# A single-core transformer layer: reordered fill, edge columns from PSUM, a direct transposed inverse transform, and other PSUM banks at the end

**Trace summary.** How to read it: one execution, slowest core, us unless ns; L and a number is a source line. 1 busy time by engine, 2 the same in 40 slices (tenths; PEclk the granted TensorE clock), 3 DMA queues, 4 the chain that set the end, 5 groups by cost and what they waited for, 6 DMA issues and landing times.

```text
span 201.4 us, 4217 instructions
## 1 busy us (share of the span) xinstructions
PE 184.9 (92%) x1444; PEld 178.3 (89%) x1444; DVE 167.5 (83%) x389; ACT 115.7 (57%) x261; POOL 111.4 (55%) x119
## 2 busy tenths in 40 slices
PE   5799888886999999999999999999999996999990
PEld 5587677785999999999999999999999986998990
DVE  0649989998799789997999799979999799557853
ACT  2467474667056973599257925795459734861800
POOL 1178939999381756367455737283718344741211
PEclk9999999999999999999999999999999999999998
DMA  3994012000110005000500023000300030010101
GB/s 122 288 419 177 0 32 77 0 5 0 54 50 3 0 7 156 0 3 0 146 14 2 2 68 92 0 3 1 104 5 0 2 107 0 0 52 3 54 0 52
DMA packets 7130, 10.56 MB, mean 52 GB/s; under 512 B 707, under 2 KB 5062, under 8 KB 6854
## 3 DMA queue, kind: packets, MB, share of 16 engines
q1 hardware_dynamic: 7110, 10.31, 15.5%
HBM read 8.21 MB, written 2.10 MB: 51 GB/s over the span
## 4 chain that ended last, share of the span: by engine, by line
PE 66%; DVE 12%; POOL 8%; issue 6%; DMA 2%; ACT 2%; SPq 1%; POOLq 0%; DVEq 0%; ACTq 0%
PE bank L300 15%; PE bank L304 8%; PE bank L453 7%; PE bank L454 6%; PE bank L457 6%; PE bank L502 5%; PE bank L503 5%; PE bank L511 5%; POOL w_lo L1064 3%; POOL h_lo L1051 2%; DMA ssm<-ssmT_in 2%; DVE acc L762 2%; PE bank L445 1%; PE bank L425 1%; DVE MG L811 1%
## 5 line engine op out<-in xcount | busy, mean ns | idle before, releaser
L1058 POOL TENSOR_TENSOR rstd<-var_eps,mhalf 128x2 f32<-128x2 f32 x15 | 11.0, 735 | 54.9 <-DVE var_eps L861 54.9
L1051 POOL TENSOR_TENSOR h_lo<-h_f,h_hi 128x512 fp32r<-128x512 f32 x28 | 36.5, 1317 | 5.3 <-ACT h_hi L656 5.3
L654 ACT ACTIVATE h_f<-bank,cols 128x256 f32<-128x256 f32 x64 | 30.6, 485 | 9.2 <-PE bank L457 9.0
L453 PE MATMUL bank<-x1T_hi,w_hi 128*128 128x256 f32 x128 | 33.1, 284 | 1.9 <-DVE r L896 1.7
L454 PE MATMUL bank<-x1T_hi,w_lo 128*128 128x256 f32 x128 | 32.9, 282 | 0.0
L502 PE MATMUL bank<-w_hi,h_hi 128*128 128x256 f32 x128 | 31.9, 287 | 0.0
L503 PE MATMUL bank<-w_lo,h_hi 128*128 128x256 f32 x128 | 31.3, 282 | 0.0
L762 DVE SCALAR_TENSOR_TENSOR acc<-bank,cols,acc 128x255 f32<-128x255 f32 (+1 forms) x64 | 26.5, 472 | 1.6 <-ACT acc L603 1.6
L656 ACT ACTIVATE h_hi<-bank,cols 128x256 fp32r<-128x256 f32 x56 | 27.6, 493 | 0.0
L453 PEld LDWEIGHTS bank<-x1T_hi,w_hi 128*128 128x128 f32 x128 | 24.1, 188 | 2.3 <-issue 1.8
L457 PE MATMUL bank<-x1T_lo,w_hi 128*128 128x256 f32 x128 | 24.3, 281 | 0.0
(11 more groups left out here) (125 smaller groups left out, 502.8 us busy)
## 6 DMA issues: line engine op xcount, KB each, us to landing
x_f<-u_in SPq DMA_DIRECT2D x8, 256.0 KB, 3.0
w_f<-w_in SPq DMA_DIRECT2D x2, 1024.0 KB, 7.9
u_f<-uT_in SPq DMA_DIRECT2D x7, 256.0 KB, 3.3
out<-r SPq DMA_DIRECT2D x7, 256.0 KB, 3.3
wqkv_f<-wqkvT_in SPq DMA_DIRECT2D x3, 256.0 KB, 4.5
tables<-tables_in SPq DMA_DIRECT2D x1, 320.0 KB, 4.8
ssm<-ssmT_in SPq DMA_DIRECT2D x1, 256.0 KB
h_f<-uT_in SPq DMA_DIRECT2D x1, 256.0 KB, 5.5
```

Of the source, the lines that this page charges most:

```text
L453: pe.matmul(HID[g][:, j, :], w1_hi[:, fs[k]], x1T_hi[:, k, :], start=k == 0, stop=False)
L654: last = act.activation(h_f[:, g, j, :], HID[g][:, j, :], ACT.Gelu_apprx_tanh, bias=bias)
L1051: pool.tensor_tensor(h_lo[:, 2 * g:2 * g + 2, :], h_f[:, g, :, :], h_hi[:, 2 * g:2 * g + 2, :], ALU.subtract).then_inc(h_lo_done, 1)
```

**Old kernel.**

| | us |
|---|---|
| median of 3 runs (lowest to highest) | 205.3 (204.7 to 209.11) |
| profiled execution, its own time | 203.87 |
| profiled execution, its span | 201.4 |
| TensorE matmul busy | 184.9 (92%) |
| VectorE busy | 167.5 (83%) |
| ScalarE busy | 115.7 (57%) |
| GpSimd busy | 111.4 (55%) |
| granted TensorE clock, mean | 0.996 |

**Task.**

```python
q, k, v = (einsum('blh,eh->ble', u, W) + b for W, b in qkv)      # 256 x 256 weights
q, k = dwconv3(q, convq_w, convq_b), dwconv3(k, convk_w, convk_b) # 3 taps, causal (2 zeros ahead)
kv = k * v
y = irfft(rfft(kv, 512) * rfft(ssm_kernel, 512))[..., :256]
y = (y + kv * D_skip) * q
x1 = layernorm(u + einsum('blh,eh->ble', y, Wo) + bo)
h = gelu(x1 @ w1 + b1)                                            # 1024 hidden
out = layernorm(x1 + sigmoid(x1 @ router + rb) * (h @ w2 + b2)
                + x1)   # scatter-add onto the hidden states, then the outer residual
```

**Change tried.**

1. SyncE starts its semaphores (the list `started`) after its first nine loads are issued, not before.
2. TensorE's first matmuls read a tile of zeros that VectorE sets first of all; there are eight of them, not six.
3. Columns 0 and 1 of the accumulator are now made by VectorE straight from PSUM, with a bias of their own (`edge_columns`, two instructions for each convolution); ScalarE's first tap leaves them out, and `mend_edge` (one instruction for each) is gone.
4. For sequence 0, the inverse transform swaps its operands and writes the transposed form; the copy to `y` and the transposes are left out, and VectorE gates it at once, between the two shifted taps of sequence 1.
5. The weight splits stand in another order on ScalarE and GpSimd. GpSimd does the rests of the third projection weight and of the tables earlier, waits for both `z` of sequence 0 before the rests of `w1`, does three of four rests of `w2` before the products of sequence 1, and waits for `z_lo` of sequence 1 before the fourth.
6. On TensorE the first of the three projections of sequence 2 goes ahead of `forward32(1)`, the second ahead of the transposes of `x1` of sequence 0.
7. In the last two sequences the up projections write banks 5, 0, 1, 6, not 7, 0, 1, 5; the first no longer waits for `r2_ready` of the sequence before.

```diff
+        warm = sb("warm", [P, P])
-        edge = sb("edge", [P, 2, KD, PAD])
-        tap_sum = sb("tap_sum", [P, 2, KD])
+        edge = sb("edge", [P, 3, 2, KD])
         HID = [bank[7], bank[0], bank[1], bank[5]]
+        HID_LAST = [bank[5], bank[0], bank[1], bank[6]]
+        def hid(s, g):
+            return (HID if s < S - 2 else HID_LAST)[g]
...
         def _(sp):
-            for done, one in started:
-                sp.sem_inc(done, one)
             sp.dma_start(u_f[:, :, :], uT[0]).then_inc(ld_u, 16)
...
             sp.dma_start(u1_f, uT[1]).then_inc(ld_u1, 16)
+            for done, one in started:
+                sp.sem_inc(done, one)
...
             def inverse32(s):
+                pe.wait_ge(filt_set, 1)
                 pe.wait_ge(z_ready, 2 * s + 2)
-                for b in range(NT):
-                    for n in range(2):
-                        last = pe.matmul(Y[:, b, :], tables[:, (2 + n) * P:(3 + n) * P], z[:, n, b, :], start=n == 0, stop=n == 1)
+                for e in range(KD):
+                    for b in range(NT):
+                        for n in range(2):
+                            last = pe.matmul(YT[:, e, b * P:(b + 1) * P], z[:, n, b, e * P:(e + 1) * P],
+                                             tables[:, (2 + n) * P:(3 + n) * P], start=n == 0, stop=n == 1)
                 last.then_inc(y_ready, 1)
...
-                if g == 0:
+                if g == 0 and front:
                     pe.wait_ge(r2_ready, 2 * s + 1)
                 elif g == 3 and front:
                     pe.wait_ge(conv_step[0], 4 * (s + 2) + 4)
+                elif g == 3 and mid:
+                    pe.wait_ge(conv_step[1], 4 * S)
...
             def body(i, mid=True, front=True, load=True, first=False):
-                if front:
+                if first:
+                    project(i + 2, which=(1,))
+                elif front:
                     project(i + 2, which=(0,))
                 transpose_x1(i)
-                if front:
+                if first:
+                    project(i + 2, which=(2,))
+                elif front:
                     project(i + 2, which=(1, 2))
...
-            pe.wait_ge(ones_set, 2)
-            keep_warm(Y, 6)
+            pe.wait_ge(warm_set, 1)
+            keep_warm(Y, 8)
...
             inverse32(0)
             project32(1, 2, 0)
-            transpose_y(0)
             project32(1, 2, 1)
             attention_out32(0)
             transpose_kv(1)
+            project(2, which=(0,))
             forward32(1)
-            schedule(pe, body)
+            schedule(pe, body, start=1)
...
-                    act.activation(acc[:, m, e, :], projected(s, 2 * m, e), ACT.Identity, bias=tap_bias[:, 1 - m, e, 2:3],
+                    act.activation(acc[:, m, e, PAD:], projected(s, 2 * m, e)[:, PAD:], ACT.Identity, bias=tap_bias[:, 1 - m, e, 2:3],
...
             first_tap(0, 0)
             split_wqkv(0)
             split_wqkv(1)
+            split_wqkv(2)
+            split_weight(ld_tab, tab_hi[:, :], tables[:, 0:4 * P], tab_hi_done)
             act.wait_ge(filt_ready, 1)
...
-            split_wqkv(2)
-            split_weight(ld_tab, tab_hi[:, :], tables[:, 0:4 * P], tab_hi_done)
+            split_w1(0)
             first_tap(0, 1)
-            split_w1(0)
+            split_w1(1)
             first_tap(1, 0)
-            split_w1(1)
             split_u(2)
-            keep_y(0)
             split_w1(2)
             split_w1(3)
             split_weight(ld_wo, wo_hi[:, :], wo_f[:, :], wo_hi_done)
+            split_w2(0)
+            split_w2(1)
+            split_w2(2)
             first_tap(1, 1)
...
+            split_w2(3)
             keep_kvT(1)
-            for g in range(NG):
-                split_w2(g)
             norm1(0)
...
+            def edge_columns(s, m, e):
+                dve.wait_ge(tapped, 4 * s + 2 * m + (e + 1 if s == m == 0 else KD))
+                wcol = (C_KW, C_QW)[m] + 2 * KD + e
+                dve.scalar_tensor_tensor(out=acc[:, m, e, 0:PAD], in0=projected(s, 2 * m, e)[:, 0:PAD],
+                                         scalar=cols[:, wcol:wcol + 1], in1=tap_bias[:, 1 - m, e, 0:PAD],
+                                         op0=ALU.mult, op1=ALU.add).then_inc(edged[m], 1)
             def shifted(s, m, taps=(1, 0)):
                 for tap in taps:
+                    if tap == 1 and not s == m == 0:
+                        for e in range(KD):
+                            edge_columns(s, m, e)
...
-            def mend_edge(s, m):
-                dve.wait_ge(conv_step[m], 4 * s + 2)
-                a = acc[:, m, :, 0:PAD]
-                dve.tensor_tensor(a, a, edge[:, 1 - m, :, :], ALU.subtract).then_inc(edged[m], 1)
...
             filter_products(0, 1)
+            shifted(0, 1, taps=(1,))
             filter_sums(0, 0)
-            shifted(0, 1, taps=(1,))
             filter_sums(0, 1)
             shifted(0, 1, taps=(0,))
-            mend_edge(0, 1)
-            shifted(1, 0)
-            mend_edge(1, 0)
+            shifted(1, 0, taps=(1,))
             gate_y(0)
+            shifted(1, 0, taps=(0,))
             make_kv(1)
             shifted(1, 1)
-            mend_edge(1, 1)
             residual1(0)
...
             rest_wqkv(0)
             rest_wqkv(1)
+            rest_wqkv(2)
+            rest(tab_hi_done, tab_lo[:, :], tables[:, 0:4 * P], tab_hi[:, :], tab_lo_done)
             pool.wait_ge(ld_bo, 16)
             add_bo(0)
             add_products(0, 0)
             add_products(0, 1)
-            rest_wqkv(2)
-            rest(tab_hi_done, tab_lo[:, :], tables[:, 0:4 * P], tab_hi[:, :], tab_lo_done)
+            pool.wait_ge(z_ready, 2)
             rest_w1(0)
             rest_w1(1)
             split_u(2)
             rest_w1(2)
+            rest_w1(3)
+            rest(wo_hi_done, wo_lo[:, :], wo_f[:, :], wo_hi[:, :], wo_lo_done)
+            rest_w2(0)
+            rest_w2(1)
             deviation(0, 0, x1_ready, 0)
-            rest_w1(3)
+            rest_w2(2)
             add_products(1, 0)
             add_products(1, 1)
-            rest(wo_hi_done, wo_lo[:, :], wo_f[:, :], wo_hi[:, :], wo_lo_done)
-            for g in range(NG):
-                rest_w2(g)
+            pool.wait_ge(z_lo_done, 4)
+            rest_w2(3)
             add_bo(1)
             schedule(pool, body, start=1)
```

More of the change, by code:

```diff
@@ L152, in program @@
         b2_hi_done, b2_lo_done, b2_set = sem("b2_hi_done"), sem("b2_lo_done"), sem("b2_set")
-        sel_set = sem("sel_set")
+        sel_set, warm_set = sem("sel_set"), sem("warm_set")
         cols_set = sem("cols_set")
@@ L309, in keep_warm @@
                 for _ in range(count):
-                    pe.matmul(bank[:, 0, 0:P], sel_f[:, :], sel_f[:, :], start=True, stop=True)
+                    pe.matmul(bank[:, 0, 0:P], warm[:, :], warm[:, :], start=True, stop=True)
             def tab(n):
@@ L382, in attention_out32 @@
                 pe.wait_ge(ld_wo, 16)
-                pe.wait_ge(filt_set, 1)
                 pe.wait_ge(y2_ready, s + 1)
@@ L413, in inverse @@
                     pe.wait_ge(tab_lo_done, 1)
-                after(pe, y_kept, s)
+                after(pe, y_kept, s - 1)
                 after(pe, r2_ready, 2 * s)
@@ L421, in transpose_y @@
             def transpose_y(s):
-                pe.wait_ge(y_kept, s + 1)
+                pe.wait_ge(y_kept, s)
                 for e in range(KD):
@@ L446, in transpose_x1, with hidden @@
                 last.then_inc(x1T_ready, 1)
-            def hidden(g, j, hi=True, lo=True):
+            def hidden(s, g, j, hi=True, lo=True):
                 fs = [slice(k * DFF + (2 * g + j) * P, k * DFF + (2 * g + j + 1) * P) for k in range(KD)]
@@ L452, in hidden @@
                     for k in range(KD):
-                        pe.matmul(HID[g][:, j, :], w1_hi[:, fs[k]], x1T_hi[:, k, :], start=k == 0, stop=False)
-                        pe.matmul(HID[g][:, j, :], w1_lo[:, fs[k]], x1T_hi[:, k, :], start=False, stop=False)
+                        pe.matmul(hid(s, g)[:, j, :], w1_hi[:, fs[k]], x1T_hi[:, k, :], start=k == 0, stop=False)
+                        pe.matmul(hid(s, g)[:, j, :], w1_lo[:, fs[k]], x1T_hi[:, k, :], start=False, stop=False)
                 if lo:
                     for k in range(KD):
-                        last = pe.matmul(HID[g][:, j, :], w1_hi[:, fs[k]], x1T_lo[:, k, :], start=False, stop=k == KD - 1)
+                        last = pe.matmul(hid(s, g)[:, j, :], w1_hi[:, fs[k]], x1T_lo[:, k, :], start=False, stop=k == KD - 1)
                     return last
@@ L475, in ffn_up_first @@
                     hidden_bank(s, g, mid, front)
-                    hidden(g, 0, lo=False)
+                    hidden(s, g, 0, lo=False)
                 pe.wait_ge(x1T_lo_done, s + 1)
                 for g in range(2):
-                    hidden(g, 0, hi=False)
-                    hidden(g, 1).then_inc(hid_ready, 1)
+                    hidden(s, g, 0, hi=False)
```

(41 more changed lines are left out.)

**Effect.** The kernel now needs 3.5% less time.

| | before | after |
|---|---|---|
| median, us | 204.93 | 197.78 |
| lowest to highest of 5 runs, us | 204.7 to 209.11 | 197.32 to 197.94 |
| profiled execution, its own time, us | 203.87 | 197.5 |
| its span, us | 201.4 | 195.6 |

The ratio is 0.9645 (95% interval 0.9625 to 0.9664): the change takes 7.15 us off the median. Single executions of the kernel before fall into groups some microseconds apart, while those of the changed kernel lie within 0.6 us; this matters for the cause.

The account below looks back on a forecast made before the run. TensorE was taken to bound the kernel once the fill is over, so only waits in the fill and last two sequences count: 205.3 - 4.2 (fill) - 1.1 (end) = 200.0 us, range 197.9 to 202.3 us.

Parts of the forecast that it names:

- the fill: All before the first feed-forward block: shorter TensorE waits for h and z_lo and an earlier start, taken as 4.2 us.
- The end: Last two sequences: another bank removes a 1.7 us wait for the residual; 1.1 us of it was taken as gain.
- TensorE bounds the kernel behind the fill: After 52 us TensorE waits only 2.4 us in all, so only waits in the fill and last two sequences count.
- a line of GpSimd's rests and slow `z_lo` beside them: In the fill: four w2 rests (6.35 us), then the bias on x (1.43 us), delay h; z_lo took 3.45 us beside GpSimd.
- the gate of sequence 0: In the fill: without copy and transposes, and with z not slowed by GpSimd, it runs near 21.5 us, from 24.16.
- the rests of `h`: GpSimd work late in the fill, forecast to start near 40.2 us, where it started at 44.6.
- The loss of 3 us: In the fill: w2 work ahead of sequence 0's deviation makes x1 3 us later; time about 206 us.
- The start: SyncE's first load, issued at 1.68 us behind the semaphore starts; about 0.9 us of that should go.
- VectorE's `z_lo` would stop it: In the last two sequences: TensorE comes earlier to the inverse transform, which needs z_lo from busy VectorE; gain held to 1.1 us.
- The edge instructions: On VectorE: two in place of one cost about a tenth of a microsecond more each time, off the path.
- The base: The starting time of 205.3 us, from which only 4.2 and 1.1 us were subtracted.

**Why the direction was right and the size too small.**

**What failed.** The forecast took 5.3 us off 205.3 us: 4.2 us in the fill (all that comes before the first feed-forward block), 1.1 us at the end, nothing else. Measured were 7.15 us. Two terms of that sum failed. The fill was put 1.0 us too small: it gave 5.2 us. And the sum subtracted waits read inside the span of one execution, of 203.87 us, from a median of 205.3 us. So it put two things at nothing: how far a typical execution lies above the traced one, which fell by 0.8 us, and the time outside the span, which fell by 0.6 us; together 1.35 us. The end, 0.4 us too high, and 0.1 us between made up the rest.

**Main cause.** The gain comes from the fill, and there from VectorE no longer standing behind GpSimd. VectorE instructions that read two tiles in SBUF did not run while GpSimd worked on SBUF; they stood for one of its instructions, or until its whole run was over. Five such instructions (the sums `z` three times, their rests `z_lo` twice) took 7.59 us in the kernel before and 3.45 us in the changed one. In the changed kernel with GpSimd's old order alone put back they took 8.54 us, and the time was 202.95 us, against 197.78 us for the changed kernel: 5.2 of the 7.15 us were lost, and the span, 201.6 us, was that of the kernel before. With the new order kept but its two waits for VectorE taken out, one 0.80-us instruction stood for 10.61 us, and the executions took 200.6 to 201.2 or 210.1 to 210.5 us. It is the two waits, together with the rests moved into time in which VectorE reads PSUM, that make the fill shorter. The orders do not do it alone: put into the kernel before without the rest of the change, they gave 201.82 to 208.79 us. The tile of zeros for TensorE's first matmuls, which start at 1.05 us in place of 1.7, and the new places of two projections on TensorE were not tried by themselves. The Trainium skill ("SBUF — State Buffer", section "Who interferes with whom") states that a VectorE instruction with two SBUF inputs contends with a GpSimd instruction that reads SBUF, and that one with at most one SBUF input, outside its 2-port modes, does not. The traces agree for instructions on two tiles: the gate and the products, with one operand in PSUM, kept their 0.69 us beside GpSimd, and the sums and `z_lo`, with both in SBUF, did not. One instruction with a single SBUF input, `neg_mean` on 128x2 elements, also stood beside GpSimd, for 1.35 us in place of 0.17; whether it ran in such a mode, no run here shows.

**Where the kernel is bound.** The prediction said that TensorE bounds the kernel behind the fill, so that only waits in the fill and in the last two sequences count. This was right: two marks between the fill and the last sequences move by 5.23 and 5.06 us.

**The fill, put at 4.2 us: it gave 5.2 us.** The prediction had the mechanism, a line of GpSimd's rests and slow `z_lo` beside them. What it mis-sized is when that line ends: the gate of sequence 0, expected at 21.5 us, came at 20.86, and the rests of `h` (the activations of the feed-forward block), expected at 40.2 us, came at 39.35. They moved by 5.23 us, and the end of the first down projection, which needs them, moved by the same 5.23 us. Two variants show what 40.2 us would have meant. With the direct inverse transform undone the rests started at 40.23 us, with the early start undone at 40.43 us; in both traces TensorE waited 1.0 us for them, and the spans were 196.6 and 196.7 us in place of 195.6.

TensorE does not wait for these rests in the changed kernel's trace, but that is no sign that it had time to spare. Behind its 2.0-us wait for `x1` it ran at the lower clock for some 3 us and so arrived later itself. In a trace with the same span and the clock at 1.00 there (edge instructions on SBUF put back) it waits 0.6 us for them. The 2.0 us for `x1` holds a price of the change that the prediction left out of its sum: `neg_mean`, 1.2 us longer beside the `w2` rests that now run ahead of the deviation. The loss of 3 us that the prediction feared from these rests did not come; the deviation still started earlier than before, at 28.85 us in place of 30.06.

**The start, put at 0.9 us.** The first load did move from 1.68 to 0.74 us. With the semaphore starts ahead of the loads again the changed kernel took 198.29 us, 0.5 us more. The direct inverse transform, whose gate moved by 1.6 us, was likewise worth 0.5 us: undone, 198.29 us. Both figures compare runs of two chips. The traced spans are 1.0 and 1.1 us apart from the changed kernel's, the medians of the spans 0.5 us. The changed kernel's traced execution had the fastest start of all: its first sixteen projection matmuls took 3.64 us, those of the variants with the inverse transform and the early start undone 4.35 and 4.56.

**The end, put at 1.1 us: it gave some 0.7 us.** The wait of 1.7 us for the residual is gone with the other bank. But TensorE then waits 0.4 us for a rounded activation and 0.24 us for the transposed input in the same sequence, and its matmuls there are busy for 0.3 us longer (16.66 against 16.32 us). That VectorE's `z_lo` would stop it, as the prediction argued, was not what happened; the waits that came back are for ScalarE. This part was read from the two traces and not tried alone.

**The edge instructions, put at a tenth of a microsecond more, off the path: this step failed as well.** It took the old instruction as cheap. The two new ones together take 0.33 to 0.43 us in the changed kernel's fill. The single old one, on 128x4 elements, takes 0.15 us when GpSimd is idle; in the trace of the kernel before its median was 0.38 us, and right ahead of the gate it took 0.98:

```profile
23.26 0.98 DVE L769 TENSOR_TENSOR acc<-acc,edge 128x4 f32<-128x4 f32 x1
```

In one trace of the kernel before with the new orders alone, the first of them took 5.33 us behind GpSimd's rests, and TensorE waited 4.8 us for what follows. With only this instruction put back, the changed kernel took 197.34, 197.73, 204.7 and 205.31 us. In the kernel before, making the edge from PSUM moved the median by only 0.3 us; of eleven executions on that chip before, five were at 209 us and above, and of six after, none. On another chip the kernel before, unchanged, had none in seven, so this may be chance. So this part is worth at most 0.4 us in the traced execution of the kernel before (span 201.0 against 201.4 us), and, as far as four executions tell, 7 us in some executions of the changed kernel without it. Whether the same instruction is behind the 209-us executions of the kernel before is open; none of them was traced.

**The base, put at nothing: it gave 1.35 us.** This part of the difference does not show in the spans of the two traces. The traced execution of the kernel before took 203.87 us against a median of 204.93, the changed kernel's 197.5 us against 197.78; that makes 0.8 us. The time outside the span was 2.5 us in one and 1.9 us in the other, 0.6 us. With the 5.8 us of the spans this is the 7.15 us. The prediction read its sum from one execution, which was a short one of a kernel whose executions spread. A second trace of it, at 204.6 us, had the same waits behind the start, but its first sixteen projection matmuls took 6.16 us in place of 3.96 at the same granted clock: part of the spread is there, and its cause is open. The time outside the span is no effect of the early start, as it stayed at 1.8 us with that undone; in other executions of the kernel before it was 1.75 to 2.58 us.

**What to carry to other kernels.**

Before moving work to GpSimd, or reordering what it has, list VectorE's instructions with two SBUF operands in the same stretch and make GpSimd wait for those that are on the path; taking two such waits out cost 3 us in the short executions here and over 12 us in the long ones, though the order of the rests stayed. Where one of two operands can be read from PSUM, two small instructions there (0.33 us) can be better than one on SBUF (0.15 us alone, 0.45 to 5.33 us beside GpSimd). A kernel whose executions fall into groups may have such a race in it: look for a tiny instruction with a long duration before trusting the sum of one trace. And take a gain read from one trace off that execution's own time, not off the median.

**What the runs showed of the hardware that was not expected.**

A VectorE instruction with two SBUF inputs may get no turn between back-to-back GpSimd instructions. It then stands for the whole run: 10.61 us across eight of them in one trace, 5.33 us across four in another. In other traces it got its turn after one (0.68 us for an edge instruction within a run of four rests, 1.38 to 1.78 us for one `z`). So one program has two very different times; what decides between them in an execution, no run here shows.

TensorE's clock fell after a short pause in one trace and not in another. In the changed kernel's trace TensorE idled for 1.96 us ahead of the transposes of `x1`, and the granted clock then stood at 0.50 (1.2 GHz of 2.4) until past 34 us; the windows:

```profile
30.00:31.00 1.00, 0.00 (x0) 0.00 (x0) 1.00 (x3) 0.89 (x2) 1.00 (x2) 1.00 0.00 0
31.00:32.00 1.00, 0.75 (x5) 0.75 (x5) 1.00 (x3) 1.00 (x3) 1.00 (x2) 0.66 0.00 0
32.00:33.00 1.00, 1.00 (x7) 1.00 (x6) 1.00 (x3) 0.70 (x2) 0.81 (x2) 0.50 0.00 0
33.00:34.00 1.00, 1.00 (x6) 1.00 (x6) 1.00 (x3) 0.00 (x0) 1.00 (x1) 0.50 0.00 0
34.00:35.00 1.00, 1.00 (x8) 1.00 (x7) 1.00 (x2) 0.41 (x1) 0.01 (x1) 0.63 0.00 0
```

The same pause of 2.0 us in the kernel with the late start left it at 1.00. With GpSimd's old order put back a pause of 1.95 us was followed by over 6 us at 0.50. The lower clock seems to cost the changed kernel nothing: its executions with mean clocks of 0.984 and 0.998 took 197.32 and 197.78 us. The traces suggest why: with the clock at 1.00 TensorE arrives earlier and waits for GpSimd's rests of `h` instead (0.6 us in a variant with the same span).
